# The second layer of the last token tile in two column halves, with its norm and store by halves and two sums of squares on GpSimd

**Profile.** One profiled execution on the slowest core, in us unless ns is written; L12 is line 12 of the kernel. 1 busy time (PEld: TensorE's weight loads), 2 busy tenths in 40 slices (PEclk: granted clock), 3 DMA queues, 4 the chain that ended last, 5 costly groups with the idle time before them and its releaser, 6 DMA issues.

```text
span 198.2 us, 3971 instructions; the slowest of 8 cores (195.3 to 198.2 us)
## 1 busy us (share of the span) xinstructions
PE 188.2 (95%) x1564; PEld 170.6 (86%) x1564; DVE 143.7 (72%) x249; ACT 128.2 (65%) x208; POOL 17.9 (9%) x31
## 2 busy tenths in 40 slices
PE   7599999999999999999999999999999999999970
PEld 7599999999899999989999999999888688568730
DVE  0485696952857998968925798677759698776893
ACT  2399826836999928994779984575343389456601
POOL 5000000020002002001100200200201300111021
PEclk9969999999999999999999999999999999999996
DMA  6799999999999883997996000000000000000002
GB/s 129 209 310 327 350 325 324 336 316 335 334 275 309 257 297 99 276 310 302 279 289 282 5 0 0 3 2 0 0 0 3 0 3 0 3 0 5 0 0 106
DMA packets 8081, 31.72 MB, mean 160 GB/s; under 512 B 1024, under 2 KB 1024, under 8 KB 7040
## 3 DMA queue, kind: packets, MB, share of 16 engines
q1 hardware_dynamic: 7776, 31.20, 49.6%
q10 hardware_dynamic: 288, 0.28, 0.4%
HBM read 30.95 MB, written 0.52 MB: 159 GB/s over the span
## 4 chain that ended last, share of the span: by engine, by line
PE 86%; DMA 4%; DVE 3%; issue 3%; ACT 2%; POOLq 0%; POOL 0%; SPq 0%; DVEq 0%; ACTq 0%
PE pj L402 42%; PE y L673 4%; PE y L461 4%; PE y L460 4%; PE y L462 4%; DMA xt<-x_t 4%; PE ot L433 3%; PE sc L411 3%; PE pj L354 2%; PE pj L645 2%; PE misc L645 2%; PE misc L528 2%; PE sc L412 2%; PE ot L434 2%; PE misc L402 1%
## 5 line engine op out<-in xcount | busy, mean ns | idle before, releaser
L402 PE MATMUL pj<-x_hi,w_hi 128*128 128x256 f32 x176 | 50.5, 295 | 0.0
L402 PE MATMUL pj<-x_hi,w_lo 128*128 128x256 f32 x176 | 48.6, 283 | 0.0
L402 PE MATMUL pj<-x_lo,w_hi 128*128 128x256 f32 x176 | 48.6, 283 | 0.0
L1035 DVE TENSOR_TENSOR w_lo<-raw,w_hi 128x1024 fp32r<-128x1024 f32 x31 | 38.0, 1253 | 8.3 <-ACT w_hi L790 8.2
L402 PEld LDWEIGHTS pj<-x_hi,w_hi 128*128 128x128 f32 x176 | 33.9, 197 | 0.0
L402 PEld LDWEIGHTS pj<-x_lo,w_hi 128*128 128x128 f32 x176 | 33.2, 191 | 0.0
L402 PEld LDWEIGHTS pj<-x_hi,w_lo 128*128 128x128 f32 x176 | 33.1, 191 | 0.0
L790 ACT ACTIVATE w_hi<-raw 128x1024 fp32r<-128x1024 f32 (+1 forms) x29 | 29.4, 1038 | 1.1 <-DMA raw<-w_pairs 1.1
L1082 DVE SCALAR_TENSOR_TENSOR tern<-wf,thr,tern 128x1024 f16<-128x1024 f32 x16 | 20.3, 1279 | 2.2 <-ACT tern L806 2.2
L1458 POOL TENSOR_TENSOR sq_sum<-sq_sum,sq 128x512 f32<-128x512 f32 x6 | 7.8, 1300 | 115.7 <-ACT sq L752 115.7
L806 ACT ACTIVATE tern<-wf,thr 128x1024 f16<-128x1024 f32 x16 | 17.9, 1144 | 0.0
(11 more groups left out here) (243 smaller groups left out, 400.4 us busy)
## 6 DMA issues: line engine op xcount, KB each, us to landing
raw<-w_pairs SPq DMA_DIRECT2D x39, 512.0 KB, 10.7
wf<-w_ffn SPq DMA_DIRECT2D x8, 1024.0 KB, 10.4
raw<-w_pairs SPq DMA_DIRECT2D x2, 256.0 KB, 6.1
xr<-x_rows SPq DMA_DIRECT2D x1, 512.0 KB, 16.1
xt<-ctx_t SPq DMA_DIRECT2D x1, 512.0 KB, 16.9
out<-y_out SPq DMA_DIRECT2D x2, 256.0 KB, 2.0
xt<-x_t ACTq DMA_DIRECT2D x1, 256.0 KB, 4.5
xt<-x_t SPq DMA_DIRECT2D x1, 256.0 KB, 7.3
```

The lines of the kernel that those rows point to most:

```text
L402: last = mm(bank[:, half * SEQ:(half + 1) * SEQ], a, b, start=i == 0, stop=i == len(order) - 1)
L1035: tt(lo, part(p, j), hi.bitcast(F32), ALU.subtract).then_inc(w_split, 1)
```

**Old kernel.**

- time, median of 3 runs: 198.73 us (198.43 to 198.84)
- time of the profiled execution: 199.97 us
- span of the profiled core (4): 198.2 us; the eight cores 195.3 to 198.2 us
- granted TensorE clock, core 4: 0.984 of full speed
- busy: PE, DVE, ACT, POOL: 188.2, 143.7, 128.2, 17.9 us
- a 128x512 float32 add on GpSimd (L1458, six in the attention part): 1300 ns
- a 128x1 inverse root on GpSimd (`hrstd`, L1451): 549 ns
- the two stores of the output, 256 KB each: 2.0 us from issue to landing

**Task.**

```python
def bitlinear(x, w):
    xn = layer_norm(x)                       # eps 1e-6
    x_hat = absmax_quant(xn)
    w_hat = ternarize_weights(w)             # sign(round(w / gamma)) * gamma
    return jnp.einsum('bsd,od->bso', x_hat, w_hat)

h = bitlinear(x, w_fc)                       # 512 -> 2048
h = jax.nn.gelu(h, approximate=False)
y = bitlinear(h, w_proj)                     # 2048 -> 512, normalizes h by its mean and variance
x = _layernorm(x + y)                        # eps 1e-5
```

**Change tried.** For tile 1 each product of the second layer is made as two of 256 columns, into two banks: `y[:, 1, 0:256]` and `sc[:, 0, 0:256]`. In its last step all products of the left half come first, then those of the right half, and the small matmul that sums the squares stands after the first two products of that step (before: after the sixth product of step 6). Since `sc[:, 0, ...]` also holds the sum of `h` of tile 0, `h_variance(0)` moves ahead of step 4's work on VectorE and TensorE waits for it. Tile 1's row operation, statistics, norm and store go by halves, the left half's store from ScalarE's queue. The squares of steps 5 and 6 are added on GpSimd; those of the other steps stay on VectorE.

```diff
--- before.py
+++ after.py
@@ -41,6 +41,8 @@
 X_SCALE = 64.0
 H_SCALE = 8.0
 HIGH_ON_ACT = 1, 2, 3, 5, 6
+ADD_ON_POOL = 5, 6
+ADD_ON_DVE = 1, 2, 3, 7
 U_CAP, U_FREE = 70.0, 20.0
 
 WO_PLACE = {LAST - 1: (LAST - 1, V), LAST: (LAST, Q)}
...
@@ -284,9 +290,17 @@
         def unit_no(t, half):
             return 2 * t + half + 1
 
-        def adds_by(s):
-
-            return s // TILE_STEPS * (TILE_STEPS - 1) + s % TILE_STEPS
+        def square_added(engine, s):
+
+            if s in ADD_ON_POOL:
+                engine.wait_ge(pool_added, ADD_ON_POOL.index(s) + 1)
+            else:
+                engine.wait_ge(hsq_added, ADD_ON_DVE.index(s) + 1)
+
+        LAST_Y = [y[:, 1, 0:SEQ], sc[:, 0, 0:SEQ]]
+
+        def columns(half):
+            return slice(half * SEQ, (half + 1) * SEQ)
 
         block = ctx.enter_context(nc.Block())
 
@@ -326,9 +340,10 @@
                     sp.dma_start(xr[:, :, :], x_rows).then_inc(xr_in, 16)
                     sp.wait_ge(x_split, XT_CUTS)
                     sp.dma_start(xt[:, :, :], ctx_t).then_inc(ctx_in, 16)
-            for t in range(BT):
-                sp.wait_ge(o_ok if t else o_first_ok, 1)
-                sp.dma_start(out[t, :, :], y_out[:, t, :]).then_inc(stored[t], 16)
+            sp.wait_ge(o_first_ok, 1)
+            sp.dma_start(out[0, :, :], y_out[:, 0, :]).then_inc(stored[0], 16)
+            sp.wait_ge(half_out, 2)
+            sp.dma_start(out[1, :, columns(1)], y_out[:, 1, columns(1)]).then_inc(stored[1], 16)
             for t in range(BT):
                 sp.wait_ge(stored[t], 16)
 
@@ -670,8 +685,22 @@
                     if between and n == 2 * STEP_TILES - 2:
                         between()
                     w = tern[:, FC_SLOTS + f // 4, (f % 4) * HID:(f % 4 + 1) * HID]
-                    last = mm(y[:, t, :], h, w, start=start, stop=stop)
+                    if t:
+                        last = mm(LAST_Y[0], h, w[:, columns(0)], start=start, stop=stop)
+                        last = mm(LAST_Y[1], h, w[:, columns(1)], start=start, stop=stop)
+                    else:
+                        last = mm(y[:, t, :], h, w, start=start, stop=stop)
                 last.then_inc(step_done, 1)
+
+            def proj_last(between):
+
+                for half in range(2):
+                    for n, (f, h, start, stop) in enumerate(h_parts(STEPS - 1)):
+                        if half == 0 and n == 2:
+                            between()
+                        w = tern[:, FC_SLOTS + f // 4, (f % 4) * HID:(f % 4 + 1) * HID]
+                        last = mm(LAST_Y[half], h, w[:, columns(half)], start=start, stop=stop)
+                    last.then_inc(half_done, 1)
 
             def squares_total(t):
 
@@ -699,6 +728,7 @@
             squares_total(0)
             fc(5)
             add_h_sums(4)
+            pe.wait_ge(hvar_ok, 1)
             proj(4)
             fc(6)
             fc(7)
@@ -707,8 +737,8 @@
 
             add_h_sums(6)
             add_h_sums(7)
-            proj(6, between=lambda: squares_total(1))
-            proj(7)
+            proj(6)
+            proj_last(between=lambda: squares_total(1))
 
         @block.scalar
         def _(act):
@@ -917,8 +947,8 @@
                     square_to = hsq_sum[:, s // TILE_STEPS, :]
                 else:
                     square_to = hsq[:, s % 2, :]
-                    if s > 2:
-                        act.wait_ge(hsq_added, adds_by(s - 2))
+                    if s > 2 and (s - 2) % TILE_STEPS:
+                        square_added(act, s - 2)
                 fn(square_to, hid[:, s % 2, :], ACT.Square).then_inc(hsq_ok, 1)
 
             def high_h(s):
@@ -965,6 +995,9 @@
 
             act.wait_ge(o_bias_ok, 1)
             fn(y_out[:, 0, :], y_out[:, 0, :], ACT.Identity, scale=rstd[:, 2, 0, 0:1], bias=o_bias[:, 0:1]).then_inc(o_first_ok, 1)
+            act.wait_ge(half_out, 1)
+            act.dma_start(out[1, :, columns(0)], y_out[:, 1, columns(0)]).then_inc(half_stored, 16)
+            act.wait_ge(half_stored, 16)
 
         @block.vector
         def _(dve):
@@ -1298,17 +1331,17 @@
             def add_squares(s):
 
                 t = s // TILE_STEPS
-                if s % TILE_STEPS:
+                if s in ADD_ON_DVE:
                     dve.wait_ge(hsq_ok, s + 1)
                     if s % TILE_STEPS > 1:
-                        dve.wait_ge(hsq_added, adds_by(s - 1))
+                        square_added(dve, s - 1)
                     tt(hsq_sum[:, t, :], hsq_sum[:, t, :], hsq[:, s % 2, :], ALU.add).then_inc(hsq_added, 1)
                 if s % TILE_STEPS == TILE_STEPS - 1:
                     for n, width in enumerate((2 * P, P)):
                         if n:
                             dve.wait_ge(hsq_folded, 2 * t + n)
                         else:
-                            dve.wait_ge(hsq_added, adds_by(s))
+                            square_added(dve, s)
                         tt(hsq_sum[:, t, 0:width], hsq_sum[:, t, 0:width], hsq_sum[:, t, width:2 * width],
                            ALU.add).then_inc(hsq_folded, 1)
 
@@ -1339,6 +1372,8 @@
                 dve.wait_ge(col_ok, 1)
                 dve.wait_ge(x2_ok, t + 1)
                 link(stt(x2[:, t, :], col_sum[:, :], sc_mean[:, c], x2[:, t, :], ALU.mult, ALU.add))
+                if t:
+                    return
                 dve.wait_ge(step_done, (t + 1) * TILE_STEPS)
                 stt(y_out[:, t, :], y[:, t, :], sc_pr[:, c], x2[:, t, :], ALU.mult, ALU.add).then_inc(summed, 1)
 
@@ -1347,15 +1382,29 @@
                 norm_stats(2, t, y_out[:, t, :], o_stat, o_mv)
                 ts(var_e[:, 2, t, 0:1], mv[:, 2, t, 1:2], LN_EPS, None, ALU.add).then_inc(o_var, 1)
 
+            def last_rows(half):
+
+                dve.wait_ge(half_done, half + 1)
+                stt(y_out[:, 1, columns(half)], LAST_Y[half], sc_pr[:, 1:2], x2[:, 1, columns(half)], ALU.mult,
+                    ALU.add).then_inc(half_summed, 1)
+                dve.wait_ge(half_summed, half + 1)
+                v.bn_stats(half_stats[:, half, :], y_out[:, 1, columns(half)]).then_inc(half_stat, 1)
+
+            def last_variance():
+                dve.wait_ge(half_stat, 2)
+                v.bn_aggr(mv[:, 2, 1, :], half_stats[:, :, :]).then_inc(o_mv, 1)
+                dve.wait_ge(o_mv, 2)
+                ts(var_e[:, 2, 1, 0:1], mv[:, 2, 1, 1:2], LN_EPS, None, ALU.add).then_inc(o_var, 1)
+
             def output_bias(t):
 
                 dve.wait_ge(o_rstd, t + 1)
                 ts(o_bias[:, :], rstd[:, 2, t, 0:1], mv[:, 2, t, 0:1], -1.0, ALU.mult, ALU.mult).then_inc(o_bias_ok, 1)
 
-            def output_norm(t):
-                dve.wait_ge(o_rstd, t + 1)
-                ts(y_out[:, t, :], y_out[:, t, :], mv[:, 2, t, 0:1], rstd[:, 2, t, 0:1], ALU.subtract,
-                   ALU.mult).then_inc(o_ok, 1)
+            def last_norm(half):
+                dve.wait_ge(o_rstd, 2)
+                ts(y_out[:, 1, columns(half)], y_out[:, 1, columns(half)], mv[:, 2, 1, 0:1], rstd[:, 2, 1, 0:1],
+                   ALU.subtract, ALU.mult).then_inc(half_out, 1)
 
 
             mask_last(1)
@@ -1416,19 +1465,21 @@
             add_squares(2)
             split_normed(1)
             add_squares(3)
+            h_variance(0)
             for s in range(TILE_STEPS, STEPS):
                 split_h(s)
                 add_squares(s)
-                if s == TILE_STEPS:
-                    h_variance(0)
                 if s == TILE_STEPS + 1:
                     output_rows(0)
             h_variance(1)
             output_stats(0)
             output_rows(1)
+            last_rows(0)
             output_bias(0)
-            output_stats(1)
-            output_norm(1)
+            last_rows(1)
+            last_variance()
+            last_norm(0)
+            last_norm(1)
 
         @block.gpsimd
         def _(pool):
@@ -1492,7 +1543,16 @@
 
             x2_scale(1, 0)
             x2_scale(1, 1)
+            def add_squares(s):
+                pool.wait_ge(hsq_ok, s + 1)
+                if s % TILE_STEPS > 1:
+                    square_added(pool, s - 1)
+                g_.tensor_tensor(hsq_sum[:, s // TILE_STEPS, :], hsq_sum[:, s // TILE_STEPS, :], hsq[:, s % 2, :],
+                                 ALU.add).then_inc(pool_added, 1)
+
             h_scale_of(0)
+            for s in ADD_ON_POOL:
+                add_squares(s)
             h_scale_of(1)
             output_scale(0)
             output_scale(1)
```

More of the change, by code:

```diff
@@ L121, in decoder_layer @@
         o_bias = sb("o_bias", [P, 1])
+        half_stats = sb("half_stats", [P, 2, 6])
         dump = sb("dump", [P, 2 * HID], BF16)
@@ L184, in decoder_layer @@
         stored = [sem(f"stored{t}") for t in range(BT)]
+        half_stored = sem("half_stored")
         ones_ok, pool_const, dist_ok, ident_ok, tri_ok = sem("ones_ok"), sem("pool_const"), sem("dist_ok"), sem("ident_ok"), sem("tri_ok")
@@ L207, in decoder_layer @@
```

(4 more changed lines are left out.)

**Outcome.** New time over old: 1.0108, so slower.

| | before | after |
|---|---|---|
| time, median | 198.59 us (198.43 to 198.84, 4 runs) | 200.94 us (200.43 to 201.22, 4 runs) |
| ratio | | 1.0108, 95% interval 1.0083 to 1.0132 |
| time of the profiled execution | 199.97 us | 201.22 us |
| span of the slowest core | 198.2 us | 198.5 us |

A forecast was written before the change was run, and what follows sets the result against it. The prediction took TensorE to bound the whole run but VectorE the last 12 us. Its terms, +0.4 (variance) +0.35 (rows, statistics) +0.1 (norm) -0.35 (store), summed to +0.5 us: 199.2 us, range 198.6 to 199.9 us.

The forecast's parts named there:

- the variance of tile 1: On VectorE, read at 190.28 us: it moves by about 0.4 us, and with it all that VectorE has queued behind.
- the later total of the squares: On TensorE, from behind step 6's sixth product to behind two half-wide products of step 7: three full products of some 0.22 us later.
- the 0.3 us off for the freed VectorE: Step 6's add (0.68 us) leaves VectorE, so step 7's split could start some 0.3 us sooner, which TensorE gains.
- the halves: Tile 1's end on VectorE: rows and statistics +0.35 us, norm +0.1 us, last store -0.35 us in the sum.
- The bound: TensorE over the whole run, but VectorE in the last 12 us, serial from tile 1's row operation to the store.
- a little: GpSimd's adds run beside VectorE and might slow it a little; no size was given.
- The terms of row operation and statistics: Tile 1 on VectorE: 0.75 and 0.69 us become 0.46 and 0.42 us per half, so 0.3 to 0.4 us more.
- The norm in halves: Tile 1's norm, halved, costs 0.05 to 0.1 us more.
- The store: The last store has half the bytes; a 256 KB store moves for some 0.65 us, so 0.3 to 0.4 us less.

**Why the prediction was wrong.**

**The direction was right, the size was not: 0.5 us more was forecast (199.2 us, a ratio of 1.0024), and the kernel took 200.94 us, a ratio of 1.0108 (1.0083 to 1.0132), above the range of 198.6 to 199.9 us.** No single part did it. The last stretch, from the GELU of step 5 to the end of the span, grew from 17.68 to 19.56 us on the median core. The prediction gave the variance of tile 1 a delay of 0.4 us (0.7 us for the later total of the squares, less 0.3 us for VectorE freed of an add) and everything behind it 0.1 us. Counted from step 5's GELU, the variance came 1.38 us later, at 11.16 in place of 9.78 us, and the rest took 0.50 us more. The step that failed is the 0.3 us off for the freed VectorE, which was a cost of 0.4 us; a delay of 0.3 us from a reordering was not in the sum, and the halves were forecast 0.4 us too cheap. Runs that undid or isolated the parts of the change one by one divide the 1.88 us as follows:

| part of the change | cost in the stretch | shown by |
|---|---|---|
| the total of the squares later in TensorE's queue | 0.70 us | put back alone: 18.86 us |
| row operation, statistics, norm and store by halves | 0.51 us | left alone: 18.19 us |
| squares of steps 5 and 6 added on GpSimd | 0.39 to 0.45 us | put back alone: 19.17 us; alone in the kernel before: 18.13 us |
| tile 0's variance ahead of step 4's split | 0.31 us | put back alone: 19.25 us |

The four add up to 1.91 to 1.97 us; the three besides the halves, put back together, gave 1.37 us, against 1.40 us one by one. The largest, and the main cause of the slower kernel, is the later total, which the prediction had. The end hangs on what VectorE does behind the variance of tile 1, so whatever delays that variance delays the store.

**The bound was read rightly.** The prediction said that VectorE, not TensorE, sets the end of the last 12 us, and that from tile 1's row operation on everything is serial. The changed kernel bears that out: VectorE's first half row starts right behind the scaled residual, at 192.31 us, when TensorE's last product for it, issued at 190.30 us, is long done. So the column halves give nothing, as neither waits for TensorE.

**The later total of the squares: size right.** The prediction counted three full products of 0.22 us; putting the matmul back behind the sixth product of step 6 gave 0.70 us. VectorE waited 0.73 us for that matmul ahead of the variance; the fold of the squares that the matmul reads was done before it.

**Freeing VectorE of the adds: wrong in sign, and the largest single miss.** The prediction took 0.3 us off, as the add of step 6's squares, which stands on VectorE ahead of step 7's high part (the first float16 part of `h`), would leave VectorE's queue. The add did leave it, but on GpSimd it took 1.41 us and ran from 184.89 to 186.30 us, across the start of the high part at 185.42 us, which then took 1.17 us in place of 0.48 us. With the adds alone on GpSimd, in the kernel before, the high part was issued 0.28 us sooner and ended 0.4 us later. The prediction mentioned that GpSimd might slow VectorE "a little" and gave that no number, though the row for a GpSimd add (1300 ns) and the end of step 6's square on ScalarE in the trace of before already said that the two would overlap. With the adds back on VectorE the high part took 0.48 us. The other add held a smaller operation in the same way: a 128x1 product of two SBUF operands took 0.99 us in the changed kernel, ended within 0.02 us of GpSimd's add, and took 0.16 us with the adds back.

The Trainium skill's page "SBUF — State Buffer", section "Who interferes with whom", says that VectorE and GpSimd share one pair of memory ports, that a VectorE operation in a two-port mode, or one with two inputs in SBUF beside a GpSimd operation that reads SBUF, contends for them, and that the one issued later blocks entirely until the first is over. It counts `tensor_scalar`, the form of the high part, among those that can enter a two-port mode. By that rule the high part should end its own 0.48 us after GpSimd's add. The trace agrees that the later operation is held, and not in the size: the high part ended 0.29 us after the add, where GpSimd's spans are rough. Beside the inverse root of one column on GpSimd (191.25 to 191.80 us) the same 128x1 product, at 191.33 us, took 0.16 us and was not held, so the rule as a whole does not come out of these traces.

**The earlier variance of tile 0: not in the sum.** It was moved because the right half's bank also held tile 0's sum of h. Step 4's high and low part (the two float16 parts) now stand behind the variance on VectorE, and the low part ended at the start of step 5's GELU and no longer 0.34 us ahead of it. The variance itself is the smaller part of that: it ended 0.08 us after the GELU whose result the high part reads. Then VectorE stood idle for 0.30 us, for which the trace names no wait. TensorE's next work is the sums over that low part, and it waited. Everything from step 6 on came 0.29 us later: step 6's GELU 4.01 us after step 5's, in place of 3.72 us. With the variance back behind step 4's split it was 3.73 us. This delay also used up the head start of the freed VectorE: step 7's high part was issued at 6.58 us in the changed kernel and at 6.56 us before, and at 6.31 us with the variance back.

**The halves: 0.5 us, where 0.1 us was forecast.** The terms of row operation and statistics were nearly right: the estimates were 0.46 and 0.42 us per half and the trace has 0.48 and 0.43 us. From the scaled residual to the last variance it is 2.98 us in place of 2.52 us, 0.46 us against the forecast 0.35 us. The norm in halves took 0.74 us in place of 0.55 us, 0.19 us against 0.1 us. The store was mis-sized most: 0.3 to 0.4 us less was expected for half the bytes, and from the end of the norm to the end of the span it is 2.34 us in place of 2.50 us. The right half took 2.0 us from issue to landing, as the stores of 256 KB did. The left half was issued only 0.32 us before the right one and both moved in one burst; that this is why so little was saved was not tested by a run of its own.

**Outside the span: not in the sum, and in part open.** The time of an execution exceeds the span of its slowest core. In 32 executions of the kernel before, this excess was 1.68 to 1.78 us, and with GpSimd's adds alone 1.69 to 1.79 us. In the changed kernel it was 1.73 to 2.72 us (mean 2.16 us), so some 0.4 us of the measured difference lies there. It comes with the halves: with them alone the time was 1.05 us over the kernel before, of which 0.44 us in the span and 0.61 us outside it. With both half stores issued from one queue the excess was still 1.73 to 2.85 us (mean 2.10 us), so the second store queue is not the whole of it. Which part of the halves causes it, and whether it lies before the first or behind the last instruction of the span, no run here shows.

**What else stays open.** VectorE's 0.30 us of idle time ahead of step 4's high part lies beside an inverse root on GpSimd that took 0.75 us (0.55 us elsewhere). Whether that is the same contention was not tried, and the 128x1 product that another inverse root did not hold speaks against a general rule.

**What to carry to other kernels.**

Splitting the last operation gave nothing here, as the engine that runs it never waited for the first half's data: each half paid the fixed cost again and the two stores met in one burst. Whether it pays where that engine does wait was not run. Before moving work to GpSimd, lay its span over VectorE's timeline: an add that is off the critical path can hold a VectorE operation that is on it. Here that cost 0.69 us on an operation of 0.48 us, with 0.88 us of the add still to run, and not a few per cent. And count every reordering, those that a new buffer forces too, since two of the four costs here came from where a small operation stood in a queue and not from its duration.

**What the runs showed of the hardware.**

- A VectorE operation of 128x1 took 0.99 us in place of 0.16 us while GpSimd added 128x512 numbers, and one of 128x512 took 1.17 us in place of 0.48 us; GpSimd's add itself took 1.41 us against 1.30 us in the attention part. Beside an inverse root of one column on GpSimd the 128x1 operation kept its 0.16 us.
- Two products of 256 columns with the same 128x128 operand took TensorE about as long as one of 512: eight pairs in 1.74 us, into alternating banks, against 1.72 us for the eight products of the same step before.
- At 256 columns in place of 512 VectorE's row operation took 0.48 us in place of 0.75 us and its statistics 0.43 us in place of 0.69 us, so each split cost 0.21 and 0.17 us more than the whole operation.
- The time exceeded the span of the slowest core by 1.68 to 1.79 us in all 42 executions of the two kernels with a whole last store and norm, and by 1.72 to 2.85 us, with much scatter, in the 34 of the six kernels with halves.
- Two half stores issued 0.32 us apart left 2.34 us from the end of the norm to the end of the span, against 2.50 us for one store of 256 KB.
